# Values by seven quarter products, queries projected in place of keys, in an attention and feed-forward kernel

## The edit

Keys are no longer projected. The scores x (x Wk^T)^T are computed as (x Wk) x^T: the queries x Wk are projected with as many matmuls as the keys were, copied out of PSUM in fp32 by ScalarE, stored to DRAM and loaded again as the query side of the attention; the split input tiles stay in SBUF as its key side. The values are computed from quarters of x and of the value weight by seven products, each of two 128-token parts of a block, instead of eight; product 2 is accumulated on product 1's bank and product 3 on product 5's, after a copy or a sum has been read from it. VectorE adds the banks up. The sums of quarters of the input are made from the staged tiles at their first load (block 1 is loaded twice). Two places of four tiles each stage the input, the value weight and the feed-forward weights; five of the twelve feed-forward units move into the attention stage, with their loads issued by GpSimd, which now issues all stores of units too. The values of two blocks are stored to DRAM and loaded again ahead of the attention. The summed weights lie in DRAM by partition, so that a partition's products are one run when stored. Query tiles after the eighth leave through three places in turn.

```diff
-    add("first", [y for cc in range(NCH) for y in (xs(0, cc, XP[0]), ws(wk_d, 0, cc, WK), ws(wk_d, 1, cc, WK))])
-    add("wv", [ws(wv_d, h, cc, WV) for h in range(2) for cc in range(NCH)])
-    add("x1", [xs(1, cc, XP[1]) for cc in range(NCH)])
...
-    add("xq0", [xs(0, cc, XQ[0]) for cc in range(NCH)])
-    add("xq2", [xs(2, cc, XQ[2]) for cc in range(NCH)])
-    add("xq1a", [xs(1, cc, XQ[1]) for cc in range(4)])
-    add("xq1b", [xs(1, cc, XQ[1]) for cc in range(4, 8)])
+    add("xq3", [xs(q_d, 3, cc, XQ[3]) for cc in range(NCH)])
+    add("xq0", [xs(q_d, 0, cc, XQ[0]) for cc in range(NCH)])
+    add("xq2", [xs(q_d, 2, cc, XQ[2]) for cc in range(NCH)])
+    add("xq1a", [xs(q_d, 1, cc, XQ[1]) for cc in range(4)])
+    add("xq1b", [xs(q_d, 1, cc, XQ[1]) for cc in range(4, 8)])
...
+    FOURS = [("x", 0, 0, 0), ("x", 0, 1, 1), ("x", 2, 0, 0), ("x", 2, 1, 1), ("u", 0, 0, 0), ("x", 3, 0, 1),
+             ("x", 3, 1, 0), ("u", 1, 0, 1), ("u", 2, 0, 0), ("wv", 0, 0, 1), ("wv", 1, 0, 0), ("wv", 2, 0, 1),
+             ("wv", 3, 0, 0), ("u", 3, 0, 1), ("s", 1, 0, 0), ("s", 1, 1, 1), ("u", 4, 0, 0), ("u", 5, 0, 1),
+             ("u", 6, 0, 0)]
...
+    UNIT_A = {12: 7, 11: 8, 10: 9, 9: 10, 8: 11}
...
+    SORDER = [(0, "x"), (2, "x"), (3, "x"), (1, "s")]
...
+    PRODV = {1: ("11", 0), 2: ("12", 1), 3: (2, 2), 4: ("22", 6), 5: (3, 3), 6: (0, 4), 7: (1, 5)}
+    ORDER_V = (1, 6, 7, 5, 2, 4, 3)
+    GROUP = {1: 0, 2: 0, 6: 1, 7: 2, 5: 3, 3: 3, 4: 4}
+    TIMES_V = (22, 11, 21, 12)
...
+        def load_four(n):
+            kind, i, half, q = FOURS[n]
...
+                    sy.wait_ge(v_w, WU.index((kind0, i0)) + 1)
+            if kind in ("x", "s"):
+                src = [x_rows(i, c) for p in (2 * half, 2 * half + 1) for c in (p, p + 4)]
+            elif kind == "wv":
+                src = quarters(wv_d, i)
+            else:
+                src = unit_of(i)
+            for k, d in enumerate(src):
+                sy.dma_start(out=FOUR[q][:, k, :], in_=d).then_inc(ld_f[q], 16)
+
+        def load_v(t):
+            for h in range(2):
+                dst = V[t][h].rearrange("p c w -> p (c w)")
+                sy.dma_start(out=dst, in_=vs_d[t - 2, h, :, :]).then_inc(ld_v[t - 2], 16)
...
+        for n in range(2, 19):
+            load_four(n)
+        sy.wait_ge(st_wp[1], 32 * nth_there(5))
+        sy.wait_ge(st_wt[1], 32 * nth_there(5))
+        sy.wait_ge(st_s0, 64)
+        sy.dma_start(out=SBF[0], in_=s0_d).then_inc(ld_s0, 16)
+        sy.wait_ge(st_q, 128)
...
+            sy.wait_ge(st_r[i], 16 * 8)
+        loads("xq3")
+        loads("xq0", 0, 5)
+        for i in range(4):
+            sy.wait_ge(st_v[i], 64)
+        sy.wait_ge(pe_v, v_made(7, 7))
+        load_v(2)
+        sy.wait_ge(pe_v, v_made(7, 2))
+        load_v(3)
+        loads("xq0", 5)
+        loads("xq2", 0, 5)
 
         def turn(q, g):
...
+        def store_plain(u):
+            gp.wait_ge(v_wp, ku(u) + 1)
+            for h in range(2):
+                gp.dma_start(out=wc_at(u, h, 0, 3), in_=UO_P[uo_at(u)][h]).then_inc(st_wp[uo_at(u)], 16)
+
+        def store_sums(u):
+            gp.wait_ge(v_w, ku(u) + 1)
+            for h in range(2):
+                gp.dma_start(out=wc_at(u, h, 3, 7), in_=UO_T[uo_at(u)][h]).then_inc(st_wt[uo_at(u)], 16)
+
+        def load_pieces(u):
+            if u < EARLY + 2:
+                gp.wait_ge(pe_s, first(12) + 4)
+            for k, d in enumerate(unit_of(u)):
+                gp.dma_start(out=WS[u % 2][:, k, :], in_=d).then_inc(ld_u[u % 2], 16)
...
+        for p in range(4):
+            store_s0(p)
+        for u in range(EARLY):
+            store_plain(u)
+            store_sums(u)
+        gp.wait_ge(pe_v, v_made(7, 3))
         load_z(ORDER[0])
...
@@ -709,6 +945,12 @@
                 load_z(ORDER[m + 2])
             if x is not None:
                 sums(x)
+            if after(q) in UNIT_A:
+                u = UNIT_A[after(q)]
+                store_plain(u)
+                store_sums(u)
+                if u + 2 < 12:
+                    load_pieces(u + 2)
 
         for x in range(6, 37):
             sums(x)
...
-        for ss in range(2, 16):
-            kind, h, tt = proj(ss)
-            for cc in range(NCH):
-                if ss < 4:
-                    staged(N["wv"][0] + 8 * (ss - 2) + cc)
-                elif ss % 4 == 0:
-                    staged(N[f"x{tt}"][0] + cc)
-                for j in range(4):
-                    if cc == 0:
-                        te.wait_ge(v_p, 4 * (ss - 2) + j + 1)
-                    x = XP[tt]
-                    if kind == "K":
-                        c = slice((4 * h + j) * 128, (4 * h + j + 1) * 128)
-                        a = (WK[0][:, cc, c], WK[1][:, cc, c])
-                        b = (x[0][:, cc, :], x[1][:, cc, :])
-                    else:
-                        a = tuple(y[:, cc, j * 128:(j + 1) * 128] for y in x)
-                        b = tuple(y[:, cc, h * 512:(h + 1) * 512] for y in WV)
-                    mm = triple(PS[(ss % 2) * 4 + j], a, b, cc == 0, cc == NCH - 1)
-                    if cc == NCH - 1:
...
+        for t in range(1, 4):
+            x = XT[t]
+            for j in range(8):
+                te.wait_ge(a_q, 8 * (t - 1) + j + 1)
+                for i, cc in enumerate(CC):
+                    if j == 0 and i % 2 == 0:
+                        te.wait_ge(v_x, x_done(t, i // 2))
+                    mm = triple(PS[j], wq_at(i, j), (x[0][:, cc, :], x[1][:, cc, :]), i == 0, i == 7)
+                mm.then_inc(pe_p, 1)
+
...
+        def product_v(v, k):
+
+            t, u = v_block(v), v % 2
+            what, w = PRODV[k]
+            ps, turn = vbank(v, k), vturn(v, k)
+            if k == 2:
+                te.wait_ge(av_u1, v + 1)
+            elif k == 3:
+                te.wait_ge(vv, v_summed(v, 22))
+            elif turn < 8:
+                te.wait_ge(a_q, 24 + turn + 1)
+            else:
+                v_read(te.wait_ge, turn - 8)
...
+                    te.wait_ge(ld_s0, 16)
+            c = slice(u * 128, (u + 1) * 128)
+            for p in range(4):
+                a = operand(t, p, what)
+                mm = triple(ps, (a[0][:, c], a[1][:, c]), (WY[w][:, 0, p, :], WY[w][:, 1, p, :]),
+                            p == 0 and k not in (2, 3), p == 3, k in (2, 3))
+            mm.then_inc(pe_v, 1)
+
+        for v in range(8):
+            for k in ORDER_V:
+                product_v(v, k)
 
...
-        def low_p(ss):
-            kind, h, tt = proj(ss)
-            for j in range(4):
-                ve.wait_ge(a_p, 4 * ss + j + 1)
-                ps = PS[(ss % 2) * 4 + j]
-                if kind == "K":
-                    minus(K[tt][1][:, 4 * h + j, :], K[tt][0][:, 4 * h + j, :], ps).then_inc(v_p, 1)
-                else:
-                    c = slice(h * 512, (h + 1) * 512)
...
+        def low_plain(k):
+            ve.wait_ge(a_w, k + 1)
+            for ab, hi, lo in plain_parts(k):
+                ins = minus(lo, hi, span(pieces(k), ab))
+            ins.then_inc(v_wp, 1)
+
+        def t_sums(k):
+
+            ve.wait_ge(a_w, k + 1)
+            ve.wait_ge(v_wp, k + 1)
+            b11, b21, b22, b12 = (pieces(k)[:, i, :] for i in range(4))
+            ve.tensor_tensor(b11, b12, b11, op=ALU.subtract).then_inc(v_step, 1)
+            ve.tensor_tensor(b12, b22, b12, op=ALU.subtract).then_inc(v_step, 1)
+            done[0] += 2
+            ve.wait_ge(v_step, done[0])
+            step(ve.tensor_tensor(b22, b22, b11, op=ALU.subtract))
+            ve.tensor_tensor(b21, b21, b22, op=ALU.subtract).then_inc(v_ts, 1)
+
+        def low_sums(k):
+            ve.wait_ge(a_t, k + 1)
+            for ab, hi, lo in sums_parts(k):
+                ins = minus(lo, hi, span(pieces(k), ab))
+            ins.then_inc(v_w, 1)
...
+        def s_sums(i):
+
+            t, p, kind = s_unit(i)
+            x = x_at(t, p, kind)
+            if kind == "x":
+                ve.wait_ge(v_x, x_done(t, p))
             else:
-                ve.wait_ge(st_zero, 32)
-            step(ve.tensor_tensor(UT[:, 0:512], b12, b11, op=ALU.subtract))
-            ve.tensor_tensor(UT[:, 512:1024], b22, UT[:, 0:512], op=ALU.subtract).then_inc(v_ut, 1)
-            for m, f in enumerate((b11, b21, b22)):
-                ve.wait_ge(a_w, 5 * u + m + 1)
-                minus(ol[:, m, :], oh[:, m, :], f)
-            ve.wait_ge(v_ut, 2 * u + 1)
-            ve.wait_ge(a_w, 5 * u + 4)
-            step(minus(flat(ol, 3, 5), flat(oh, 3, 5), UT))
-
...
+        def low_s(i):
+            hi, lo = s_into(i)
+            ve.wait_ge(a_s, i + 1)
+            minus(lo.rearrange("p (e m) w -> p e (m w)", e=2), hi.rearrange("p (e m) w -> p e (m w)", e=2),
+                  x_at(*s_unit(i))).then_inc(v_sl, 1)
+
+        def add_v(out, a, ps, count):
+            ve.tensor_tensor(out, a, ps, op=ALU.add).then_inc(count, 1)
+
+        def vu2(v):
+            ve.wait_ge(pe_v, v_made(v, 6))
```

(337 more changed lines are left out.)

475 lines of the change are left out of this document (253 added, 222 removed).

## What the kernel has to compute

```python
# x: (8, 2048, 1024); attention weight W: (2048, 1024); feed-forward weights 1024 x 1024
kv = x @ W.T
K, V = kv[..., :d], kv[..., d:]
scores = einsum('bqd,bkd->bqk', x, K) + causal_mask
a = x + einsum('bqk,bkd->bqd', softmax(scores), V)
x = layernorm(x + a)
xr, xk = mu_r * x + (1 - mu_r) * x_prev, mu_k * x + (1 - mu_k) * x_prev
r = sigmoid(xr @ W_r); k = square(relu(xk @ W_k))
x = layernorm(x + r * (k @ W_v))
```

## The kernel as it stood

| | us |
|---|---|
| median of 3 runs | 1155.55 (1155.26 to 1156.59) |
| the profiled execution's own time | 1155.7 |
| its span | 1154.1 (the eight cores: 1151.5 to 1154.1) |
| TensorE (PE) busy | 1141.4 (99%) |
| VectorE (DVE) busy | 609.5 (53%) |
| ScalarE (ACT) busy | 447.9 (39%) |
| GpSimd (POOL) busy | 279.7 (24%) |

### Its profile

How to read it: one execution, slowest core, us unless ns; L and a number is a source line. 1 busy time by engine, 2 the same in 40 slices (tenths; PEclk the granted TensorE clock), 3 DMA queues, 4 the chain that set the end, 5 groups by cost and what they waited for, 6 DMA issues and landing times.

```text
span 1154.1 us, 18363 instructions; the slowest of 8 cores (1151.5 to 1154.1 us)
## 1 busy us (share of the span) xinstructions
PE 1141.4 (99%) x6143; PEld 599.4 (52%) x6143; DVE 609.5 (53%) x907; ACT 447.9 (39%) x737; POOL 279.7 (24%) x354
## 2 busy tenths in 40 slices
PE   9999999999999999999999999999999999999996
PEld 3444444444444455454454557888874444444442
DVE  4556455642353233454323467776666665576864
ACT  4444233331232021222211334666564452346664
POOL 0000000000000011122111235532333334279882
PEclk9999999999999999999999999999999999999998
DMA  7555366662253161476656665776446654677662
GB/s 186 152 169 186 89 200 201 201 174 101 77 162 96 21 114 57 118 176 157 148 121 170 178 183 152 226 210 195 139 130 184 190 175 127 176 226 216 241 222 89
DMA packets 141932, 182.77 MB, mean 158 GB/s; under 512 B 44048, under 2 KB 95504, under 8 KB 141840
## 3 DMA queue, kind: packets, MB, share of 16 engines
q1 hardware_dynamic: 134512, 155.92, 47.3%
q0 software_dynamic: 7328, 25.69, 7.5%
HBM read 108.18 MB, written 64.49 MB: 150 GB/s over the span
## 4 chain that ended last, share of the span: by engine, by line
PE 91%; POOL 3%; DVE 2%; DMA 2%; issue 1%; ACT 0%; DVEq 0%; POOLq 0%; SPq 0%; ACTq 0%
PE ps L736 25%; PE ps L737 25%; PE ps L738 25%; PE ps L904 3%; PE ps L903 3%; PE ps L905 3%; PE ps L906 3%; PE ps L902 3%; PE ps L907 3%; DMA TP<-ka 1%; PE ps L825 1%; POOL X L684 1%; POOL SU L669 1%; POOL SU L670 1%; DMA STG<-x 0%
## 5 line engine op out<-in xcount | busy, mean ns | idle before, releaser
L669 POOL TENSOR_TENSOR SU<-TP 128x256 f32<-128x256 f32 x48 | 42.5, 885 | 181.2 <-DVE TP L1084 135.9
L1143 DVE TENSOR_TENSOR OUT<-SN,ps 128x512 f32<-128x512 f32 x94 | 64.0, 681 | 35.8 <-PE ps L738 34.7
L637 POOL DMA_DIRECT2D Z<-xtok x16 | 8.9, 555 | 289.2 <-PE ps L738 288.3
L1143 DVE TENSOR_TENSOR SN<-SN,ps 128x512 f32<-128x512 f32 x72 | 49.2, 683 | 36.6 <-PE ps L738 35.7
L706 POOL DMA_DIRECT2D x1t<-XTS x32 | 24.5, 767 | 173.7 <-ACT XTS L1349 172.9
L1333 ACT ACTIVATE PROB<-ps,NEGM 128x512 f32<-128x512 f32 (+3 forms) x36 | 22.6, 633 | 102.8 <-DVE NEGM L1036 102.8
L1349 ACT COPY XTS<-ps 128x512 f32<-128x512 f32 x32 | 18.4, 585 | 111.4 <-PE ps L825 111.4
L1068 DVE SCALAR_TENSOR_TENSOR Z<-ps,RZ,Z 128x512 f32<-128x512 f32 x16 | 12.0, 749 | 73.8 <-PE ps L907 71.7
L1455 ACT ACTIVATE OUT<-OUT 128x512 f32<-128x512 f32 x32 | 20.1, 628 | 62.7 <-DVE OUT L1143 62.7
L670 POOL TENSOR_TENSOR SU<-TP 128x256 f32<-128x256 f32 x48 | 42.1, 877 | 6.9
L684 POOL TENSOR_TENSOR X<-X,RR 128x512 f32<-128x512 f32 x30 | 40.8, 1373 | 11.1 <-DVE RR L1185 11.0
(11 more groups left out here) (449 smaller groups left out, 3502.4 us busy)
## 6 DMA issues: line engine op xcount, KB each, us to landing
STG<-x1t SPq DMA_DIRECT2D x64, 256.5 KB, 5.0
STG<-x SPq DMA_DIRECT2D x56, 256.0 KB, 5.5
WA<-wc SPq DMA_DIRECT2D x28, 512.0 KB, 6.9
Z<-xtok POOLq DMA_DIRECT2D x16, 512.0 KB, 4.7
x<-Z POOLq DMA_DIRECT2D x16, 512.0 KB, 4.9
x1t<-XTS POOLq DMA_DIRECT2D x32, 256.0 KB, 2.8
ka<-OUT SPq DMA_DIRECT2D x32, 256.0 KB, 3.3
r<-OUT SPq DMA_DIRECT2D x32, 256.0 KB, 3.0
```

Of the source, the lines that this page charges most:

```text
L669: step(gp.tensor_tensor(s1, a21, a22, op=ALU.add))
L1143: ve.tensor_tensor(out, a, ps, op=ALU.add).then_inc(count, 1)
```

## Forecast, written ahead of the run

The prediction took TensorE to bound the kernel where the change acts: 1155.55 us less 20.6 us for 96 matmuls gives 1134.9 us; with 1 to 2 us possibly lost, it forecast 1136 us, range 1133.5 to 1143.

## On the chip

The kernel now needs 1.1% more time.

The changed kernel takes 1168.62 us (median of 4 runs, 1164.79 to 1170.72) against 1155.73 us: a ratio of 1.0108 with a 95% interval of [1.0084, 1.0132]. It is slower by about 13 us, where 1136 us was predicted. The profiled execution took 1164.79 us, with cores from 1149.7 to 1163.2 us; before the change the cores lay within 3 us of each other.

What follows compares the result with a forecast made beforehand.

Steps and rivals of the forecast that it cites:

- The saved work: Values, on TensorE: seven products in place of eight leave 672 of 768 matmuls; the 96 saved are worth 20.6 us.
- The added work lies on other engines, and little is lost: Whole kernel: additions fall on VectorE and DMA beside TensorE; 1 to 2 us lost at the attention seam and start together.
- 100 of 145 us for VectorE: Values: VectorE's sums, low halves, weight units, input sums and split queries were estimated at 100 us within 145 us.
- a DMA that was 0.49 to 0.62 busy: Query stores and the fourth reload: some 10 MB more were to go beside a DMA 0.49 to 0.62 busy.
- the seam into the attention: Change from values to attention: 4 MB of values return ahead of the last query tiles; with the start, 1 to 2 us.
- the start: First 14 us, only 42 matmuls: loads without five staging tiles could lose a little; with the attention seam, 1 to 2 us.
- The rival that was named: Values: TensorE waits 2.6 us for VectorE's sums per part, 21 us, plus 2 at the seam: 1158 us; same 0.03, slower 0.05.

## Review

### Why the prediction was wrong

- **The saved work: right.** Seven products instead of eight were to save 96 matmuls, 20.6 us. With the value weights split in time (two of the three feed-forward units ahead of them left out), and without the transfers of the five units in the attention, the stretch from the first projection matmul to the last value matmul took 311.3 us on the best core against 331.3, 20.0 us less, and the 672 value matmuls ran back to back in 145.0 us on every core.
- **"The added work lies on other engines, and little is lost": this step failed.** It compared sums of busy time, 100 of 145 us for VectorE. The sum was about right (88.8 of 145.0 us where nothing held the values up) and decided nothing. The path was an order: ScalarE casts a tile, VectorE finishes it, GpSimd stores it, and the next tile writes to the same place. The added transfers, put beside a DMA that was 0.49 to 0.62 busy, got no time in the sum either: the DMA moved 25 MB more where 10 were counted, and ScalarE stood 13.5 us for the stores of the first query tiles alone.
- **Main cause of the outcome: the weights of the values were ready too late.** Three feed-forward units ahead of them shared one output place, and ScalarE, in program order, stood 10.2 and 11.8 us for stores from it to land, after 13.5 us for stores of query tiles. TensorE stood 12.4 us on the slowest core in two gaps, restarting at a granted clock of 1.2 GHz after each; that core kept 3.5 us of the 20.6 at the end of the values. With places of their own for two of the units, and nothing else changed, the kernel went from 1.0108 to 1.0018 times the time before, and the two cores without a gap of over 1.1 us at the value products ended at 1137 us, where 1136 had been predicted. The prediction named the seam into the attention and the start as places of risk, not the seam into the values; at the seam into the attention TensorE had no gap.
- **Second cause, not in the sum at all: the five units in the attention.** The prediction priced neither their loads and stores nor the waits for them. The stretch of the attention rose from 358.7 us to between 362.9 and 371.0. Without the transfers, with all of the units' casts and sums left in (and the reciprocal root of the layer norm moved ahead on GpSimd), it was 360.2 us on every core: the transfers and what waits for them were the price, the work on VectorE and ScalarE at most 1.5 us.
- **What the parts were worth.** The prediction was missed by 32.6 us. Worked out from the ratios of the runs that take the causes away one after another (1.0108, 1.0018, 0.9941, 0.9880, in this order), places of their own for two units gave back some 10 us, no transfers of units in the attention 9, and two units less ahead of the value weights 7; some 6 us stay open. The last two runs leave work out, so they show the price and are not kernels to use.
- **The rival that was named had the wrong place.** VectorE's sums of the products were to hold TensorE back by 2.6 us in each of eight parts. There was no such wait: between 200 and 320 us of the change, well inside the values, TensorE ran 547 recorded matmuls, against 546 in the same window before the change, and its only waits for the values were the two for their weights. The time of that rival, 1158 us, was nearer to the measured one, by accident.
- **A reading of the trace that an experiment overturned:** a root on GpSimd came 4.3 us late behind eight loads, and putting it and a unit's stores first was expected to gain 5 to 10 us. With the order changed the attention took 366.5 to 373.0 us, since two transposes by DMA were then issued in the middle of those loads. They are on the softmax's path, and on core 4 the pair took 4.7 to 5.2 us before the change, 7.3 to 8.5 in the change, 9.9 to 15.6 in the new order, and 4.2 to 4.4 without the units' transfers.

The slowest core decides. The cores of the change differ by 13.5 us (1149.7 to 1163.2), those of before by 2.6: waits for DMA differ from core to core (TensorE's for the value weights, behind those stores, came to between 8.1 and 13.8 us), and a kernel whose path runs through them pays for the unluckiest of eight.

### What to carry to other kernels

When work is taken off the busiest engine, follow the new inputs of its first instruction back through every engine's program order, with the landing time of each store whose place is reused; sums of busy time said nothing of it here. A place that is written again after a store needs a second one, or as much other work in between as the store takes under load. Loads that are moved to a quiet engine still share the DMA with what is urgent: price them by what they lie beside.

### What the runs showed of the hardware

After both gaps at the value products TensorE's first matmuls on core 4 ran at a granted clock of 1.2 GHz instead of 2.4. It had stood 9.61 us ahead of the first line; matmuls then start 0.43 us apart, and 0.22 us apart from the last pair on:

```profile
184.11 0.59 PE L978 MATMUL ps<-WY,XT3H 128*128 128x512 bf16 x1 [9.61 <-DVE WY L1204]
184.49 0.63 PE L979 MATMUL ps<-WY,XT3H 128*128 128x512 bf16 x1
184.91 0.63 PE L980 MATMUL ps<-WY,XT3L 128*128 128x512 bf16 x1
...
188.32 0.38 PE L979 MATMUL ps<-WY,XT3H 128*128 128x512 bf16 x1
188.54 0.38 PE L980 MATMUL ps<-WY,XT3L 128*128 128x512 bf16 x1
```

The second gap, of 2.83 us, was followed by the same: windows after the first gap and after the second, with the granted clock third from the end (0.50 is 1.2 GHz):

```profile
184.20:188.20 4.00, 4.00 (x10) 1.38 (x10) 2.55 (x4) 1.16 (x2) 0.00 (x0) 0.50 0.93 319
191.80:195.00 3.20, 2.98 (x7) 1.08 (x9) 0.00 (x0) 1.17 (x2) 0.00 (x0) 0.50 0.54 126
```

About ten matmuls at the lower level after the first gap cost some 2 us more, worked out as 10 x (0.43 - 0.215), and about eight after the second 1.7 us.

Transposes by DMA that Sync issues slowed down when GpSimd had loads in flight: the pair told of above took 9.9 to 15.6 us among eight loads of 256 KB, and 4.2 to 4.4 us without them. The Trainium skill, page "DMA: Bandwidth & Descriptors", section "Queues, rings and completion order", says that each DMA engine takes packets in turn from the queues that have work; the runs agree in that the transposes, on Sync's queue, got slower beside the loads on GpSimd's, but they don't show the turns.
